# Where the backward scans of batch 2 stand at batch 0's end, and how the last batch's up, gate and down products are ordered, in a four-batch transformer block on one core

### Which function is being tuned?

```python
x = x + attn(wkv(x, side, side, w1, u1, cond), w_qkv, b_qkv, w_out, b_out)
x = x + ffn(wkv(x, side, side, w2, u2, cond), W_up, W_gate, W_down)

def wkv(r, k, v, w, u, time_emb):
    tf = sigmoid(sum(time_emb))
    decay = exp(-exp(w)) * (0.5 + 0.5 * tf)
    ek = exp(min(k, 30)); ekv = ek * v
    nf, df = forward scans of ekv and ek      # a = a * decay + input
    nb, db = the same scans in reverse
    euk = exp(min(u + k, 30))
    return sigmoid(r) * (nf + nb - ekv + euk * v) / max(df + db - ek + euk, 1e-8) * (0.8 + 0.2 * tf)

attn: 16 heads of 16, causal softmax
ffn:  hidden = silu(x @ Wu.T) * (x @ Wg.T);  hidden @ Wd.T     # Wu, Wg, Wd ternary
```

### What does the change do?

- At batch 0's end the first and second refining products, `normalize(0)` and the low halves change places: only the denominator's two backward scans stay ahead, then come `normalize(0)`, first product, low halves of the keys, second product, low halves of the queries. `second_wkv(0)` moves behind `residual(0)`. The numerator's two backward scans move into batch 1: one behind `ffn_input(0)`, one behind `maxima(1, 0)`.
- In the tail tiles 0 and 1 do their `x2_hi` products ahead of both `x2_lo` products; tile 3 is done by token halves as well, its first half behind tile 2's; its second half's `x2_hi` products stand behind tile 0's `x2_lo` products.
- The high halves of the last two hidden tiles are made on ScalarE, behind the last silu. VectorE makes the low halves behind the last gate.
- The last batch's down products write channel tile 0 to `acc_ps` and channel tile 1 to `turn_ps`. The last product of each signals by itself, VectorE finishes each tile by itself, and SyncE sends each by itself.

```diff
+        def last_down_bank(ct):
+            return (acc_ps, turn_ps)[ct][:, ct, :]
...
-            sp.wait_ge(y_done, B)
-            sp.dma_start(out_d[:, B - 1], x_t[:, B - 1]).then_inc(y_out_in, 16)
-            sp.wait_ge(y_out_in, 16 * B)
+            for ct in range(CT):
+                sp.wait_ge(y_done, B + ct)
+                sp.dma_start(out_d[:, B - 1, ct], x_t[:, B - 1, ct]).then_inc(y_out_in, 16)
+            sp.wait_ge(y_out_in, 16 * (B + 1))
...
+            for i in range(EG):
+                act.wait_ge(hid_done, ET * B - EG + i + 1)
+                act.wait_ge(down_done, NG * f + 2)
+                nc.scalar.activation(hid_hi[:, 1, i], hid[:, 1, i], ACT.Copy).then_inc(last_hi, 1)
...
                     residual(f)
+                    if b == 1:
+                        second_wkv(f)
                     ffn_input(f)
+                    if b == 1:
+                        backward(0, 2, 0, (0,))
                     maxima(b, 0)
+                    if b == 1:
+                        backward(0, 2, 0, (1,))
                     gate(f, 0)
...
-                    for half in (1, 0):
-                        backward(0, 2, half)
+                    backward(0, 2, 1)
+                    normalize(0)
                     first_product(1, 0)
-                    normalize(0)
+                    low_halves(1, 1)
                     second_product(1, 0)
-                    low_halves(1, 1)
-                    second_wkv(0)
                     low_halves(1, 0)
...
-                if g == NG - 1:
-                    tail_halves(e)
-            finish(f)
+            tail_low_half(ET - 2)
+            tail_low_half(ET - 1)
+            for ct in range(CT):
+                dve.wait_ge(last_down, ct + 1)
+                nc.vector.scalar_tensor_tensor(x_t[:, f, ct, :], last_down_bank(ct), out_scale[:, 0:1], x_t[:, f, ct, :],
+                                               ALU.mult, ALU.add).then_inc(y_done, 1)
...
-            tail_up_gate(0, (0,))
-            tail_up_gate(1, (0,))
+            for part in range(2):
+                for e in range(2):
+                    tail_up_gate(e, (0,), part)
             tail_project(1)
             tail_up_gate(2, (0,))
-            for part in range(2):
-                for e in range(3):
-                    tail_up_gate(e, (1,), part)
+            tail_up_gate(3, (0,))
+            for e in range(3):
+                tail_up_gate(e, (1,), 0)
+            tail_up_gate(0, (1,), 1)
+            tail_up_gate(3, (1,), 0)
+            for e in range(1, 4):
+                tail_up_gate(e, (1,), 1)
             f = B - 1
-            for e in range(3, ET):
+            for e in range(4, ET):
                 tail_up_gate(e, (0, 1))
```

More of the change, by code:

```diff
@@ L168, in build @@
                              "down_done", "y_done", "y_out_in"))
-        last_hi, last_lo = (sem(n) for n in ("last_hi", "last_lo"))
+        last_hi, last_lo, last_down = (sem(n) for n in ("last_hi", "last_lo", "last_down"))
         tail_exp, tail_log = (sem(n) for n in ("tail_exp", "tail_log"))
@@ L780, in last_halves, with tail_low_half @@
                 nc.vector.tensor_tensor(hid_lo[:, 1], hid[:, 1], hid_hi[:, 1], ALU.subtract).then_inc(last_lo, 1)
-            def tail_halves(e):
+            def tail_low_half(e):
                 f, i = B - 1, e % EG
-                dve.wait_ge(hid_done, ET * f + e + 1)
-                dve.wait_ge(down_done, NG * f + 2)
-                nc.vector.tensor_copy(hid_hi[:, 1, i], hid[:, 1, i]).then_inc(last_hi, 1)
                 dve.wait_ge(last_hi, B + i)
@@ L1053, in down @@
                             at = (EG * g + e) * C + dt * P
-                            first = g == 0 and e == 0 and dt == 0 and half is hid_hi
-                            mm = nc.tensor.matmul(acc_ps[:, dt, :], w_tern[2][:, at:at + P],
+                            last = b == B - 1
+                            first = g == 0 and e == 0 and (dt == 0 or last) and half is hid_hi
+                            mm = nc.tensor.matmul(last_down_bank(dt) if last else acc_ps[:, dt, :], w_tern[2][:, at:at + P],
                                                   half[:, g % 2, e, :], start=first,
@@ L1058, in down @@
                                                   skip_group_check=True)
-                mm.then_inc(down_done, 1)
+                            if b == B - 1 and g == NG - 1 and e == EG - 1 and half is hid_lo:
+                                mm.then_inc(last_down, 1)
+                if not (b == B - 1 and g == NG - 1):
+                    mm.then_inc(down_done, 1)
             def rows(b, side, a, pair, n, lo, hi):
```

### What did one profiled run look like?

One profiled execution on the slowest core, in us unless ns is written; L12 is line 12 of the kernel. 1 busy time (PEld: TensorE's weight loads), 2 busy tenths in 40 slices (PEclk: granted clock), 3 DMA queues, 4 the chain that ended last, 5 costly groups with the idle time before them and its releaser, 6 DMA issues.

```text
span 176.2 us, 3834 instructions
## 1 busy us (share of the span) xinstructions
PE 147.7 (84%) x1550; PEld 97.2 (55%) x1550; DVE 148.5 (84%) x256; ACT 115.1 (65%) x182; POOL 54.4 (31%) x57
## 2 busy tenths in 40 slices
PE   0008797978998899999999899999998999997991
PEld 0008672243376556754675467546754675686870
DVE  0799998999999979999878999994689999475672
ACT  2648896987996557498667354976562548965640
POOL 8700062999910076531000655310002331000000
PEclk9999999978999999999999999999999999999997
DMA  3899322606001323543830055447210000010001
GB/s 110 345 431 420 154 91 89 122 3 119 4 2 60 123 60 60 113 79 61 200 135 18 7 118 111 81 82 180 96 55 0 4 4 0 4 63 0 4 2 60
DMA packets 7146, 16.15 MB, mean 92 GB/s; under 512 B 920, under 2 KB 4184, under 8 KB 6744
## 3 DMA queue, kind: packets, MB, share of 16 engines
q1 hardware_dynamic: 5400, 10.52, 15.6%
q0 software_dynamic: 1440, 5.24, 15.1%
q10 hardware_dynamic: 288, 0.14, 0.4%
HBM read 6.43 MB, written 1.05 MB: 42 GB/s over the span
## 4 chain that ended last, share of the span: by engine, by line
PE 37%; DVE 22%; issue 6%; ACT 4%; POOL 2%; POOLq 1%; DVEq 0%; ACTq 0%
PE attn_ps L1128 7%; DVE row_max L703 7%; PE acc_ps L1055 4%; PE attn_ps L1027 4%; PE wide L1206 3%; PE wide L1101 2%; DVE hid L771 2%; PE attn_ps L1218 2%; PE wide L1106 2%; PE acc_ps L992 2%; PE turn_ps L992 2%; POOL hid_lo L292 2%; PE attn_ps L1170 2%; DVE bwd L628 1%; PE turn_ps L1183 1%
## 5 line engine op out<-in xcount | busy, mean ns | idle before, releaser
L703 DVE TENSOR_REDUCE row_max<-wide 128x4 f32<-128x1024 f32 (+1 forms) x24 | 28.8, 1218 | 1.1 <-PE wide L1081 1.1
L263 POOL TENSOR_TENSOR extra<-extra,k_t 128x512 f32<-128x512 f32 x7 | 9.7, 1382 | 62.6 <-DVE x_lo L728 43.8
L424 ACT ACTIVATE probs<-wide 128x1024 f32<-128x1024 f32 x24 | 23.9, 1021 | 4.3 <-PE wide L1106 3.3
L462 ACT ACTIVATE silu<-attn_ps,up_scale 128x256 f32<-128x256 f32 x24 | 11.3, 476 | 21.0 <-PE attn_ps L1027 20.9
L616 DVE TENSOR_TENSOR_SCAN fwd<-decay,ek 128x256 f32<-128x256 f32 x32 | 23.1, 770 | 0.0
L628 DVE TENSOR_TENSOR_SCAN bwd<-ek,decay 128x255 f32<-128x255 f32 x32 | 20.0, 677 | 0.0
L1226 PE MATMUL wide<-ones 128*128 128x128 f32 x24 | 4.5, 369 | 13.7 <-DVE fwd L822 13.7
L292 POOL TENSOR_TENSOR hid_lo<-hid,hid_hi 128x512 f16<-128x512 f32 x9 | 11.1, 1238 | 15.4 <-ACT hid_hi L469 15.4
L1027 PE MATMUL attn_ps<-x_lo,w_tern 128*128 128x256 f16 x96 | 13.9, 273 | 1.2 <-DVE x_lo L728 1.2
L1027 PE MATMUL attn_ps<-x_hi,w_tern 128*128 128x256 f16 x96 | 14.3, 274 | 0.6 <-DVE x_hi L722 0.6
L1128 PE MATMUL attn_ps<-probs,v_pad 128*32 128x256 f32 (+1 forms) x192 | 12.6, 334 | 0.7 <-ACT probs L424 0.6
(11 more groups left out here) (150 smaller groups left out, 336.7 us busy)
## 6 DMA issues: line engine op xcount, KB each, us to landing
stack<-halves SPq DMA_DIRECT2D x24, 128.0 KB, 2.1
fwd<-extra POOLq DMA_DIRECT2D x5, 512.0 KB, 5.2
fwd<-bwd POOLq DMA_DIRECT2D x5, 512.0 KB, 4.5
w_raw<-wup_d SPq DMA_DIRECT2D x1, 1024.0 KB, 11.3
w_raw<-wgate_d SPq DMA_DIRECT2D x1, 1024.0 KB, 13.0
w_raw<-wdown_d SPq DMA_DIRECT2D x1, 1024.0 KB, 15.0
out_d<-x_t SPq DMA_DIRECT2D x4, 256.0 KB, 2.9
wqkv<-wqkv_d SPq DMA_DIRECT2D x1, 768.0 KB, 7.0
```

The costliest lines, as they stand in the source:

```text
L424: nc.scalar.activation(probs[:, j, :], flat(wide[j % 2][:, :, :]), ACT.Exp, scale=SOFTMAX_SCALE).then_inc(prob_done, 1)
L462: nc.scalar.activation(silu[:, e % 2], up, ACT.Silu, scale=up_scale[:, 0:1]).then_inc(silu_done, 1)
L703: nc.vector.tensor_reduce(out, src, AX.X, ALU.max).then_inc(max_done, 1)
```

### What were the times without the change?

| | us |
|---|---|
| median of 3 runs (177.9 to 178.07) | 177.93 |
| the profiled execution | 177.95 |
| its span, first to last instruction | 176.2 |
| PE busy | 147.7 (84%) |
| DVE busy | 148.5 (84%) |
| ACT busy | 115.1 (65%) |
| POOL busy | 54.4 (31%) |

### What happened to the run time?

Change in run time: -1.2%.

The changed kernel takes 175.59 us (median of 4 runs, 175.41 to 176.61) against 177.92 (median of 4, 177.88 to 178.07): a ratio of 0.988, with a 95% interval from 0.986 to 0.990. The profiled execution took 175.76 us, 2.19 less than before, and its span is 173.9 in place of 176.2. The forecast was 175.8. PE is busy for 146.8 us and DVE for 147.5, about 1 us less each; the chain is 36% PE and 23% DVE, as before. So the work is nearly the same, and the gain lies in waits.

A forecast was written before the change was run, and what follows sets the result against it. Neither PE nor VectorE was taken as the bound everywhere: VectorE at batch 0's end, PE in the tail. 0.90 + 0.50 + 0.68 + 0.10 = 2.18 off 177.95 gave 175.8, range 175.2 to 176.9.

The forecast's parts named there:

- batch 0's end: End of batch 0: PE sets the projection's start at 55.15, up and gate products start at 59.25 to 59.3; 0.90 gained.
- high products first: Tail, tiles 0 and 1: fewer products behind x_lo let the second half's projection start at 159.83, not 160.02; 0.19 gained.
- tile 3 by halves: Tail: tile 3's first half fills idle PE time, leaving less work behind the second half's x_lo; 0.31 gained.
- the last pair: Last two hidden tiles: with ScalarE casting, PE doesn't wait ahead of its last six products; 0.68 gained.
- the finish: Last batch's finish in two pieces of 0.42, the first starting 0.11 earlier, against 0.75 in one: no change.
- the output by tile: Last output DMA carries 128 KB in place of 256, landing in 2.1 against 2.2; 0.1 gained, bounds 0.3 either way.
- The scans: Two scans moved into batch 1 take 0.68 each in VectorE's waits; cover left 0.1, no cost taken.
- batch 1 would give none of it back: Batch 1: the 0.9 shift is carried to the end; the rival, losing it at an unshifted wait, 176.7, chance 0.06.
- The rival of a held scan: Batch 1: GpSimd's product holds a moved scan, 0.9 less 0.1 cover: 176.6, or 177.5 for two; chance 0.16.
- The tail up to the last pair: Tail before the last two hidden tiles: 0.19 from product order plus 0.31 from tile 3's halves, together 0.50 gained.
- The rival that the halves bind: Tail's end: PE waits again before down(3), for up to 0.5: 176.2; chance 0.12.
- the rival: Two held scans make PE wait over 1.5 us at 63 and its clock falls, costing 1.5 more: 179.0; chance 0.06.

The follow-up runs named there:

- batch 0's end alone: Kernel before with only the new order at batch 0's end, the tail left old: 176.46 us, ratio 0.9922.
- tile 3 whole: Changed kernel with tile 3 of the tail done with all 256 tokens again: 175.56 us, ratio 0.988.
- one output DMA: Changed kernel with the last batch sent as one 256 KB DMA behind both finish pieces: median 175.82 us, two runs at a clock of 0.998 at 175.71.
- the changed kernel's variant with the same low stretch: Changed kernel with the tail's first two tiles in the old product order: median 176.14 us, its profiled execution 175.64 us.
- two variants: Changed kernel with the tail's first two tiles in the old product order (median 176.14 us), or the last pair's casts on VectorE again (175.82 us).

### Why was the prediction right?

The total came out within some 0.2 us (175.8 against a median of 175.59), but four of its terms were off, and the errors cancel in part. That it is so close is luck: at full clock the kernel takes 175.42, and the profiled execution reached 175.76 only because it had lost 0.33 while the inputs were loaded.

| term | forecast | measured | from |
|---|---|---|---|
| batch 0's end | 0.90 | 1.45 at full clock; 1.2 with the low stretch of the earlier trace rows; 0.9 in the one run at a mean clock of 0.987 | batch 0's end alone; timelines |
| high products first | 0.19 | 0 | undone: 175.43 |
| tile 3 by halves | 0.31 | 0.14 | tile 3 whole |
| the last pair | 0.68 | 0.67 | against the timeline after |
| the finish | 0 | -0.03 | timeline after |
| the output by tile | 0.10 | 0.3 | one output DMA |
| sum | 2.18 | 2.5 at full clock; 2.19 between the profiled executions | |

*Batch 0's end.* "PE's queries last until 55.15 ... and PE, not VectorE, sets it" holds at the clock that it was read at and not at the other. 55.15 is the end of the queries in an execution whose clock had been 0.50 near 38 us; the prediction read that row for a rival only, and took 55.15 for a property of the kernel. In the execution of the changed kernel's variant with the same low stretch the projection starts at 55.00 and the products at 59.07, against 55.15 and 59.25 to 59.3 forecast: the mechanism was right there, and the gain is 1.08 at the products and 1.20 at the gate. At full clock the projection starts at 54.06, and VectorE's own list, without a gap from the scans at 50 to `x_lo`, is the bound of `x_hi`. It was forecast from the projection's end, 57.14 + 0.86 + 0.74, where in fact the residual had been waiting behind the low halves. The 0.99 seen at the first products in the profiled execution is near 0.9 by chance, since that execution had also lost 0.33 earlier.

*The scans.* Right: no hold, 0.68 each, a first gate due with little cover. It was also right that the shift would be carried to the end, and that batch 1 would give none of it back. The rival of a held scan was priced at 0.9, or 0.8 with the cover; where one was held, it took 1.69 in place of 0.68, and the gate came 1.05 and the end 1.14 later. So it was priced a little low. It fell by the order of the starts, as argued. GpSimd's product grew from 1.26 to 1.58, which the prediction hadn't allowed for; its second product starts at 63.41, when the second scan has ended at 63.11, so nobody waits for it.

*The tail up to the last pair.* "So it starts at 159.83 in place of 160.02" failed. The 160.02 had been read off the chain of waits, where a merged piece begins when it becomes critical. The timeline has this product at 159.86, just behind the heads, already in the kernel before. Nothing could be gained there, hence nothing at gate 0 either. "Tile 4 needs gate 0 ... a miss costs only itself" was the right warning, but its condition (gate 0 earlier by 0.19) had gone with the first step: PE saves 0.44, which is more than the 0.31 forecast, since products of 128 columns cost 0.056 back to back and not the 0.07 that 0.84 / 12 gives with the last one's length in it; and it waits for 0.31 of that. By the same count it put PE's arrival at tile 4 at 165.02 before the change, where the timeline has 164.86.

*The last pair.* Mechanism and size were right. PE runs through down(2) and down(3) without a gap at 0.11 a product. The rival that the halves bind didn't come: they start at 169.06 and end at 170.27, each ahead of its product.

*Finish and output.* Two pieces of 0.48 with 0.40 from start to start take 0.88 in place of 0.75, and the first starts 0.07 ahead of the last product's end (170.65 against 170.72) where it had been 0.03 behind it. That was forecast, to 0.03. The output's 0.1 was too small: the first half's issue lies beside the second piece and the last DMA lands in 1.9, not 2.1. The Trainium skill (DMA: Bandwidth & Descriptors, Anatomy of one DMA) had led to an estimate of 0.3 for the half of the bytes, by figures for the GpSimd path. The measured 0.3 agrees, though SyncE issues these DMAs.

*The clock.* The sum has no term for TensorE's clock, and that failed, though not in the way of the rival: no new gap arose. The size of the gain itself depends on the clock near 38 us, by 0.08 to 0.25 for a stretch of 3 to 4 us at 0.50 and by 1.6 for one of some 10 us. The range from 175.2 to 176.9 held the median, and every single run of the changed kernel. What the experiments don't settle is why the clock near 38 us falls in some executions and not in others: PE waits for 1.22 ahead of that place in both profiled executions, at 0.50 in one and 1.00 in the other. The rival's premise, that such a gap brings the fall, is therefore not borne out by itself. Nor is it known which of the two would be more frequent on another chip.

### What carries over to other kernels?

Before a time of the trace becomes a term of the sum, look whether the clock was down ahead of it: a wait of 0.70 was one of 1.73 at full clock, and the engine named as the bound was another. When an order removes slack, the kernel becomes faster and more sensitive, so compare it at both levels of the clock. And for a gain in a closed ring of banks, ask first for the instruction that hands back the bank; saved work of PE ends there in a wait, and another bank may be worth as much as the reordering.

### What did the runs show of the hardware?

- A VectorE scan (128 x 255, fp32) that starts 0.16 us ahead of a GpSimd product of 128 x 512 keeps its 0.68 us, and the GpSimd product takes 1.58 in place of 1.26. A scan that starts behind it takes 1.69. The maxima, which read PSUM, keep 1.20 beside it.
- The same kernel on the same chip has executions whose mean granted clock is 0.98 and others at 1.00. Behind the same wait of PE of 1.22 us near 37 us, the profiled executions of the kernel before and of two variants have a stretch at 0.50 (1.2 GHz), and two of the changed kernel have none. A stretch of 3 to 4 us cost the changed kernel 0.08 to 0.25 us, and one of some 10 us, with the filling products left out, 1.6; in the kernel before the same edit made no difference (a ratio of 0.9994 to 1.0013).
- An output of 128 KB landed in 1.9 us, one of 256 KB in 2.2.
